# Residual of a feed-forward block by two VectorE row passes instead of identity matmuls, for three of four sets

## The edit

For sets 0, 1 and 2 the residual is no longer put into the output bank by TensorE; the first product with W2 opens the bank instead. VectorE makes a tile `residual = z * ln1_g + (ln1_b + b2)` in two row operations per set (`keep_y`), from z as it stands after `norm_y`, and the pass that moves the bank out adds this tile in place of the b2 row. GpSimd adds the two bias rows once (`add_rows`). In VectorE's list the pairs for sets 0 and 1 stand at n = 26 and 28, and that for set 2 behind `norm_y(3)` in slot 1. Set 3 is left as it was.

```diff
--- before.py
+++ after.py
@@ -1370,6 +1370,8 @@
     y2, centred2 = (sb2(n, [P, NB]) for n in ("y2", "centred2"))
     stats2, mv2 = sb2("stats2", [P, G, 6]), sb2("mv2", [P, G, 2])
     vareps2, rstd2, offset2 = (sb2(n, [P, G]) for n in ("vareps2", "rstd2", "offset2"))
+    residual = [mk.sb(f"residual{f}", [P, NB]) for f in range(SETS - 1)]
+    b1b2, rows_ready, gained_done, residual_ready = mk.sb("b1b2", [P, P]), sem("rows_ready"), sem("gained_done"), sem("residual_ready")
     turn_b, out_b = (banks["A"], banks["B"]), (banks["G"], banks["H"])
     hid_b = (banks["C"], banks["D"], banks["E"], banks["F"])
     ctxT_mm, ctxT_ready, wo_mm, y_ready = (sem(n) for n in ("ctxT_mm", "ctxT_ready", "wo_mm", "y_ready"))
@@ -1419,12 +1421,15 @@
             nc.gpsimd.tensor_tensor(rstd2[s][:, at], vareps2[s][:, at], w["minus_half"][:, at],
                                     ALU.pow).then_inc(rstd2_ready, 1)
 
+        def add_rows():
+            nc.gpsimd.tensor_tensor(b1b2[:], w["ln1_b_row"][:], w["b2_row"][:], ALU.add).then_inc(rows_ready, 1)
+
         def lift(f):
             nc.gpsimd.tensor_tensor(graphs_of(x_sb, f), graphs_of(x_sb, f), every_graph(w["ln2_b_row"]),
                                     ALU.add).then_inc(lifted_ready, 1)
 
         parts = Parts()
-        parts.first_root, parts.lift = first_root, lift
+        parts.first_root, parts.lift, parts.add_rows = first_root, lift, add_rows
         parts.second_norm = second_norm
         return parts
 
@@ -1478,12 +1483,10 @@
                     pe.wait_ge(y2_ready, f)
                 first, last = half == 0 and f < SETS - 1, half == 1 or f == SETS - 1
                 graphs = range(half * G // 2, (half + 1) * G // 2)
-                if first or f == SETS - 1:
-                    added = range(G) if first else graphs
-                    for g in added:
+                if f == SETS - 1:
+                    for g in graphs:
                         nc.tensor.matmul(out_bank(f, g)[:, graph(g)], yT[s][:, graph(g)], w["ident"][:],
-                                         start=g == added[0], stop=False)
-                if f == SETS - 1:
+                                         start=g == graphs[0], stop=False)
                     cols = slice(graphs[0] * P, (graphs[-1] + 1) * P)
                     nc.tensor.matmul(by_graph(out_bank(f, graphs[0])[:, cols]), w["ident"][:],
                                      w["b2_row"][:].unsqueeze(1).broadcast_to([P, G // 2, P]), start=False, stop=False)
@@ -1492,7 +1495,7 @@
                         pe.wait_ge(hid_ready, f * BLOCKS + b + 1)
                     for g in graphs:
                         inst = nc.tensor.matmul(out_bank(f, g)[:, graph(g)], hidden[s][:, b, graph(g)],
-                                                w["Wff2_T"][:, b, :], start=False,
+                                                w["Wff2_T"][:, b, :], start=first and b == 0 and g == graphs[0],
                                                 stop=last and b == BLOCKS - 1 and g == graphs[-1])
                 inst.then_inc(ff_mm, 1)
                 if half == 0 and f < SETS - 2:
@@ -1559,6 +1562,16 @@
             after(dve, norm1.z_turned, f - 1)
             normalise(nc, dve, norm1, f, y[f % 2])
 
+        def keep_y(f):
+            if f == 0:
+                dve.wait_ge(rows_ready, 1)
+            dve.wait_ge(norm1.z_ready, f + 1)
+            nc.vector.tensor_tensor(by_graph(residual[f][:]), by_graph(norm1.z[f % 2][:]), every_graph(w["ln1_g_row"]),
+                                    ALU.mult).then_inc(gained_done, 1)
+            dve.wait_ge(gained_done, f + 1)
+            nc.vector.tensor_tensor(by_graph(residual[f][:]), by_graph(residual[f][:]), every_graph(b1b2),
+                                    ALU.add).then_inc(residual_ready, 1)
+
         def halve_y(f):
             s = f % 2
             dve.wait_ge(yT_ready, f + 1)
@@ -1569,8 +1582,8 @@
         def second_sum(f):
             dve.wait_ge(ff_mm, 2 * f + 2)
             after(dve, scaled2_ready, f - 1)
-            nc.vector.tensor_tensor(by_graph(y2[f % 2][:]), by_graph(out_bank(f, 0)[:]), every_graph(w["b2_row"]),
-                                    ALU.add).then_inc(y2_ready, 1)
+            dve.wait_ge(residual_ready, f + 1)
+            nc.vector.tensor_tensor(y2[f % 2][:], out_bank(f, 0)[:], residual[f][:], ALU.add).then_inc(y2_ready, 1)
 
         def y2_of(f, g):
 
@@ -1652,9 +1665,11 @@
             offset(f - 1)
             if f == 1:
                 norm_y(SETS - 1)
+                keep_y(SETS - 2)
 
         parts = Parts()
         parts.first_sum, parts.first_statistics, parts.first_moments = first_sum, first_statistics, first_moments
+        parts.keep_y = keep_y
         parts.begin, parts.norm_y, parts.halve_y, parts.last_ends, parts.slot = begin, norm_y, halve_y, last_ends, slot
         return parts
 
@@ -1748,6 +1763,7 @@
             pool.wait_ge(attn.shift_ready, 1)
             for slot in range(SETS):
                 p.residual(slot)
+            f.add_rows()
             for slot in range(SETS):
                 f.lift(slot)
             for slot in range(SETS - 1):
@@ -1880,7 +1896,7 @@
             t.query_maxima(8, AHEAD)
             t.clear()
             feed = {23: lambda: f.begin(0), 24: lambda: f.norm_y(0), 25: lambda: f.begin(1), 27: lambda: f.norm_y(1),
-                    29: lambda: f.halve_y(0), 31: lambda: f.begin(2), 32: lambda: f.halve_y(1), 33: lambda: f.norm_y(2)}
+                    26: lambda: f.keep_y(0), 28: lambda: f.keep_y(1), 29: lambda: f.halve_y(0), 31: lambda: f.begin(2), 32: lambda: f.halve_y(1), 33: lambda: f.norm_y(2)}
             for n in range(ALL_UNITS + 3):
                 if (n + 2) % attn.UNITS == 0 and n + 2 < ALL_UNITS:
                     t.make_shift((n + 2) // attn.UNITS)
```

## What the kernel has to compute

```python
h = relu(layernorm(x))
y = layernorm(h + attn_out, ln1_g, ln1_b)              # = z * ln1_g + ln1_b
ff = relu(y @ W1.T + b1) @ W2.T + b2
x = x + layernorm(y + ff, ln2_g, ln2_b)
```

## Where the time went without the edit

| | |
|---|---|
| time, median of 3 (lowest to highest) | 248.04 us (247.28 to 260.01) |
| profiled execution: time, and span of its slowest core | 247.42 us, 245.5 us |
| TensorE matmul busy | 211.0 us, 86% |
| VectorE busy | 189.6 us, 77% |
| ScalarE busy | 146.4 us, 60% |
| GpSimd busy | 74.8 us, 30% |
| chain that ended last: TensorE / VectorE / ScalarE | 45% / 31% / 8% |
| mean granted TensorE clock, slowest core | 0.973 |

### Profiler output for the unedited kernel

The page is one execution under the profiler, slowest core; times in us unless marked ns, Lnnn a source line. Parts: engine busy times, 40 slices in busy tenths (PEclk is TensorE's granted clock), DMA queues, the critical chain, the costliest instruction groups (busy, mean ns, idle before and its releaser), DMA issues.

```text
span 245.5 us, 5984 instructions; the slowest of 8 cores (242.7 to 245.5 us)
## 1 busy us (share of the span) xinstructions
PE 211.0 (86%) x2324; PEld 138.0 (56%) x2324; DVE 189.6 (77%) x570; ACT 146.4 (60%) x311; POOL 74.8 (30%) x78
## 2 busy tenths in 40 slices
PE   6798988989998958767888999788999999989980
PEld 1443543555443536556666665554656766977770
DVE  2699999998999796588888998745676687577463
ACT  3047555665665663787988778547555566347540
POOL 3123343433386761111112210299400111032021
PEclk9999999999999997999999999958999999999997
DMA  5990000000000000000000033120000000000111
GB/s 121 262 260 32 3 0 0 3 1 0 3 1 0 0 3 0 0 1 4 1 0 0 0 89 87 37 54 3 3 5 3 4 4 3 0 0 3 43 58 70
DMA packets 4251, 7.13 MB, mean 29 GB/s; under 512 B 640, under 2 KB 2432, under 8 KB 4096
## 3 DMA queue, kind: packets, MB, share of 16 engines
q1 hardware_dynamic: 4224, 6.76, 9.9%
HBM read 4.14 MB, written 1.05 MB: 21 GB/s over the span
## 4 chain that ended last, share of the span: by engine, by line
PE 45%; DVE 31%; issue 9%; ACT 8%; DMA 3%; POOL 2%; DVEq 1%; POOLq 0%; SPq 0%; ACTq 0%
PE bankF L1273 4%; DVE norm_z L156 4%; DVE gru_split L484 3%; PE bankG L1494 3%; DVE gru_state L557 3%; DVE gru_rn L527 3%; DMA wt_gru_pack<-in_gru_pack 3%; ACT att_probs L756 2%; DVE gru_kept L552 2%; DVE gru_split L482 2%; PE bankH L1284 2%; DVE norm_stats L121 2%; DVE gru_arg L531 1%; PE bankC L166 1%; PE bankA L1171 1%
## 5 line engine op out<-in xcount | busy, mean ns | idle before, releaser
L145 POOL TENSOR_TENSOR norm_rstd<-norm_vareps,minus_half 128x4 f32<-128x4 f32 x16 | 17.0, 1062 | 53.9 <-DVE norm_vareps L131 53.9
L121 DVE BATCH_NORM_STATS2 norm_stats<-x_sb 128x6 f32<-128x128 f32 x64 | 13.9, 280 | 4.4 <-DMA x_sb<-in_x 4.1
L574 POOL TENSOR_TENSOR gru_zh<-gru_z,gru_state 128x512 f32<-128x512 f32 x8 | 10.2, 1271 | 21.1 <-ACT gru_z L455 21.1
L156 DVE TENSOR_SCALAR norm_z<-x_sb,norm_mv,norm_rstd 128x128 f32<-128x128 f32 x48 | 14.4, 364 | 0.4 <-POOL norm_rstd L145 0.3
L145 POOL TENSOR_TENSOR ffn_norm_rstd<-ffn_norm_vareps,minus_half 128x4 f32<-128x4 f32 x4 | 4.1, 1024 | 32.1 <-DVE ffn_norm_vareps L131 32.1
L1419 POOL TENSOR_TENSOR ffn_rstd<-ffn_vareps,minus_half 128x4 f32<-128x4 f32 (+1 forms) x5 | 5.2, 1030 | 25.5 <-DVE ffn_vareps L1593 25.5
L574 POOL TENSOR_TENSOR gru_zh<-gru_z,gru_first 128x512 f32<-128x512 f32 x4 | 5.1, 1272 | 19.6 <-ACT gru_z L455 19.6
L462 ACT ACTIVATE gru_n<-gru_arg,b_in 128x512 f32<-128x512 f32 x12 | 8.7, 722 | 3.5 <-DVE gru_arg L531 3.5
L1273 PE MATMUL bankF<-attn_probs,v 128*17 128x128 f32 x256 | 10.7, 289 | 0.0
L452 ACT ACTIVATE gru_r<-bankD,b_rz 128x512 f32<-128x512 f32 x6 | 4.1, 688 | 10.2 <-PE bankD L366 10.2
L1297 ACT ACTIVATE attn_probs<-bankE 128x512 f32<-128x512 f32 x10 | 6.0, 596 | 6.9 <-PE bankC L1178 6.7
(11 more groups left out here) (387 smaller groups left out, 791.2 us busy)
## 6 DMA issues: line engine op xcount, KB each, us to landing
pack<-in_pack SPq DMA_DIRECT2D x1, 1030.5 KB, 10.4
x_sb<-in_x SPq DMA_DIRECT2D x4, 256.0 KB, 10.1
adj<-in_adj SPq DMA_DIRECT2D x4, 256.0 KB, 10.0
attn_turned<-barred SPq DMA_DIRECT2D x8, 96.0 KB, 2.1
out<-ffn_xo SPq DMA_DIRECT2D x3, 256.0 KB, 2.2
wt_gru_pack<-in_gru_pack SPq DMA_DIRECT2D x1, 579.0 KB, 6.5
attn_turned<-barred SPq DMA_DIRECT2D x8, 64.0 KB, 2.5
row_pack<-in_row_pack SPq DMA_DIRECT2D x1, 384.0 KB, 11.5
```

The lines of the kernel that those rows point to most:

```text
L121: nc.vector.bn_stats(norm.stats[i % 2][:, g, :], x[:, graph(g)])
L145: nc.gpsimd.tensor_tensor(norm.rstd[s][:], norm.vareps[s][:], w["minus_half"][:], ALU.pow).then_inc(norm.rstd_ready, 1)
L156: inst = nc.vector.tensor_scalar(z[:, graph(g)], x[:, graph(g)], norm.mv[s][:, g, 0:1], norm.rstd[s][:, g:g + 1], ALU.subtract, ALU.mult)
L574: nc.gpsimd.tensor_tensor(zh[s][:], z[s][:], h_of(k, s)[:], ALU.mult).then_inc(zh_ready, 1)
```

## On the chip

The edit hardly moved the run time (-0.48%).

The kernel after takes 246.67 us (median of 20 runs) against 247.79 us before (20 runs). The ratio is 0.9952, with a 95% interval of 0.9931 to 0.9973: a gain of 1.2 us, between 0.7 and 1.7. The ratio counts only executions in which neither die was slowed (one of the 20 after took 263.21 us), so its 1.2 us is not quite the difference of the two medians, 1.1 us. The profiled execution's slowest core spans 243.8 us (245.5 before); TensorE's matmul busy time falls from 211.0 to 206.2 us, VectorE's rises from 189.6 to 194.2 us. Of VectorE's 4.6 us, the six new passes are 4.1 us.

What follows compares the result with a forecast made beforehand. It took TensorE to carry most of the chain of waits between 199 and 230 us. 0.89 + 0.89 = 1.78, less 0.1, is about 1.7 us off some 247.7 us: 246.1 us, range 244.8 to 248.2.

Steps and rivals of the forecast that it cites:

- Sets 0 and 2 on the path, set 1 off it: Between 199 and 230 us: removing identity products of sets 0 and 2 pays; set 1's only lengthens TensorE's 0.78 us wait.
- the two terms: TensorE's chain: identity products of sets 0 and 2 removed, 0.89 us each, at most 1.78 us back.
- The price of VectorE's passes: Two pairs (2.8 us) ahead of set 2's normalisation, delaying it about 1.25 us and eating some 0.1 us of the gain.
- The third pair: Slot 1, after set 3's norm: the pair fills VectorE's wait for ScalarE, about 1.5 us, and just fits.
- The 0.1 us that it took off: Set 2's rows come at about 210.55 us, where TensorE would take them at 210.48; some 0.1 us of gain lost.
- the level of 247.7 us: Whole kernel: the starting time, some 247.7 us, from which the forecast gain of about 1.7 us was taken.
- The other side: Set 2's norm and the halves behind it come late, all pairs land on the path: +2.4 us, 250.4 us.
- The length of a pass: VectorE's new 128x512 passes: 0.68 us for one with a broadcast row, about 1.4 us a pair, 4.2 us in all.

## Afterwards

### Why the prediction was right, and where its steps missed

**The main cause.** The identity matmuls of sets 0 and 2 stood in slots that TensorE filled without a pause (a slot is TensorE's feed-forward work for one set); without them each of the two slots is 0.82 us shorter (8.37 to 7.55 us, 7.06 to 6.24 us), about 1.65 us in the traces of all eight cores. With these two sets put back to identity matmuls and only set 1 left changed, the stretch from the transpose of set 0 to the end of the last VectorE pass was 43.84 to 43.87 us, as before the change. The timed gain of 1.2 us (0.7 to 1.7) holds the 1.65 us at its upper end; what separates the two is not shown. It does not lie behind the stretch: from there to the end of the span a core takes 3.64 us before and 3.67 us after (means of eight cores). Ahead of it, the start of slot 0 scatters by 3 to 4 us from core to core in either kernel.

**Sets 0 and 2 on the path, set 1 off it: shown.** The prediction had only the identity matmuls of sets 0 and 2 on the path. It read this from one wait for VectorE's rows, 0.78 us in front of the transpose of set 3, behind set 1's identity matmuls. It held: the wait grew to 1.60 us and slot 1 stayed at 9.38 us. With set 1's identity matmuls put back alone the stretch stayed at 42.2 us and the wait was 0.77 us again. The change took 24 matmul records from TensorE; 8 of them only lengthened a wait.

**The size of the two terms: a little large.** The prediction took 0.89 us a set, as the chain has it; 0.82 us came out. The 16 W2 products that follow take 1.86 us on the chain where they took 1.79. Nearly all of the excess sits in one matmul, the first to read the last hidden block: the next one starts 0.18 us behind it instead of 0.11 us. ScalarE's row for that block,

```profile
208.87 0.68 ACT L1529 ACTIVATE ffn_hidden<-bankF,pack 128x512 f32<-128x512 f32 x1
```

ends at 209.55 us, and that matmul starts at 209.63 us. So the identity products had also covered the wait for the last Relu; without them it shows by some 0.07 us. The run with set 1's identity matmuls put back bears out the first half: in slot 1 the same 16 products take 1.95 us again in the timeline, against 2.02 us in the kernel after. That it is the Relu they wait for is read from the place of the long step and from the times above; no run moved the Relu alone.

**The price of VectorE's passes: right that it is small, wrong in how it comes about.** Two pairs of passes that make residuals stand in VectorE's list ahead of set 2's normalisation. The prediction had that normalisation about 1.25 us late, so that its rows would miss TensorE by some 0.1 us. Counted from the transpose of set 0, the normalisation started 10.75 us behind it instead of 10.06: only 0.69 us late. The rows were ready at 209.77 us, 0.38 us before TensorE took them. TensorE's row for this, before:

```profile
211.21 0.60 PE L166 MATMUL bankA<-ident,ffn_norm_z 128*128 128x128 f32 x4
```

And after:

```profile
210.15 0.60 PE L166 MATMUL bankA<-ident,ffn_norm_z 128*128 128x128 f32 x4
```

The step that failed was the count of VectorE's idle time. From 2.8 us of passes it took 1.26 us ahead of a division and 0.27 us ahead of set 2's normalisation itself. The 0.27 us could not be filled: there VectorE waits for GpSimd's root, which starts from a VectorE pass that stands behind both pairs, so the wait moves along with them and is 0.27 us in the kernel after too. Two gaps that could be filled were left out; the timeline before has both:

```profile
200.27 1.12 DVE L156 TENSOR_SCALAR ffn_norm_z<-ffn_y,ffn_norm_mv,ffn_norm_rstd 128x128 f32<-128x128 f32 x4 [0.44 <-POOL ffn_norm_rstd L145]
...
204.00 0.49 DVE L1341 TENSOR_TENSOR ctx<-bankH,attn_inv 128x128 f32<-128x128 f32 x2
204.60 0.69 DVE L1543 TENSOR_TENSOR ffn_y<-bankA,h 128x512 f32<-128x512 f32 x1
```

Counted from start to start, the first pair takes 1.33 us, but set 1's normalisation behind it starts only 0.80 us later than before: 0.53 us went into the wait for the root that the first row shows. The second pair adds 1.45 us, because its first pass waits for that normalisation to end, and 1.35 us of this went into the gap ahead of the division. The gap ahead of the sum at 204.60 took another 0.20 us. So 2.78 - 0.53 - 1.35 - 0.20 is 0.70, against the 0.69 us measured; the 2.8 us for the passes were right, the gaps were not. The prediction also set a start from the chain's list (211.37 us) against an end from the timeline (209.31 us). In the timeline that transpose starts at 211.21 us, so by its own count the loss would have been over 0.2 us. The 0.1 us that it took off was never lost: with the pairs left out altogether (and the residual with them) the stretch was 42.2 us, as with them. The third pair was forecast to just fit into VectorE's wait for ScalarE in slot 1, about 1.5 us, and it did, with 0.24 us left.

**Two misses that cancel.** The prediction's 2 x 0.89 less 0.1 was 1.7; it should have been 2 x 0.82 with nothing taken off, 1.64, and the traces show about 1.65. That the sum agrees so closely with the traces is in part luck, as the two misses are of opposite sign. The time forecast, 246.1 us, lies 0.6 us under the 246.67 us measured; from the level of 247.7 us that it started from, its own sum gives 246.0. The measured time lies inside its range of 244.8 to 248.2 us, but that range would also have held no gain at all.

**The other side.** The prediction's strongest way to a slower kernel was that the pairs land on the path, for 2.4 us more (it gives 250.4 us, where its level makes 250.1). It was closer than VectorE's busy share suggests: with every pair run twice the stretch rose by 2.6 us, above that of the kernel before. The room in front of set 2's transpose was some 0.3 us (0.38 us less the 0.06 us by which TensorE started behind the rows in that run, where it did wait), and 2.89 us of extra passes came through as 2.6.

**The length of a pass.** The prediction took 0.68 us for a pass, and the new passes last 0.68 to 0.69 us. The pass that writes the residual, a float32 addition of 128x512, takes 691 to 693 ns in the trace. The Trainium skill, VectorE: DVE Perf Modes, section "The TRN2 errata — SBUF-src ops pay a fixed extra latency per instruction", gives 691 ns for a float32 addition of two tensors of 512 elements a partition; the trace agrees.

### What to carry to other kernels

When work is taken from the busiest engine, price it slot by slot: in a slot that this engine fills, nearly the whole of it comes back (0.82 us of 0.89 here, twice); in one where it waits for another engine, and that engine does not itself wait for the work taken away, none does, and the wait row grows by what was taken (0.78 to 1.60 us here). Before moving work to an engine with idle time, add up every gap that lies ahead of the next hand-over, those of a few tenths too, and compare the sum with what is added; the engine's busy share does not show it (VectorE was busy 80% of the span in the kernel after, and passes of 2.89 us more made the stretch 2.6 us longer). A gap can be filled only by passes that stand inside it: where the pass that sets off the wait stands behind the new ones, the whole gap moves along (0.27 us here). Where the whole effect is smaller than the scatter of the time, a stretch between two fixed instructions, read on all cores, can show in one execution what many timed runs leave wide, though for that stretch alone and not for the whole time.

### What the runs showed of the hardware

In the kernel after, two VectorE passes that depend on each other through a semaphore start 0.72 us apart, 0.04 us more than the 0.68 us that the first lasts. A pass followed by one that has nothing left to wait for overlaps its successor: the pass of 200.23 us, 0.69 us long, has the next instruction start at 200.84, 0.08 us before its end. That is why a pair costs 1.33 us when independent work follows and 1.45 us when another dependent pass does; taking the first figure for the second accounts for some 0.24 of the 0.3 us by which the kernel with every pair run twice rose more than expected.
